# Fewer and reordered transfers ahead of the loop, a cheaper net taken by pairs of tiles, and a loop body of 24 superblocks, in a two-layer graph kernel

## The chip, the cores and the metric

The kernel runs on one core of a Trainium2 chip. The time is that of the device for one execution, in microseconds, median of several runs; lower is better. TensorE (PE) multiplies matrices, VectorE (DVE) and ScalarE (ACT) work on tiles, GpSimd (POOL) fills constants and issues the indirect gathers, SyncE (SP) issues most plain transfers. Each engine runs its own program and waits on semaphores.

## The reference

There are N = 12500 nodes with 128 features and E = 400000 edges sorted by destination, each with 96 attributes and a type.

```
h   = relu(layernorm(x))
alp = tbl[type] + tbl[type_mirrored]            # tbl = alpha, entry 0 set to 0
x1  = x + segment_sum((h @ W0)[src] * alp, dst) + bias
h   = relu(layernorm(x1))
agg = mean of edge_attr over the edges with src = node   # N x 96
z   = relu([h, agg] @ W1 + b1) @ W2 + b2
z   = z * sigmoid(z @ Wa + ba)
out = x1 + relu([h, z] @ W3 + b3) @ W4 + b4
```

`type_mirrored` is the list of types with its first and second T = 193750 entries exchanged.

## The kernel before

**Sizes.** The edges are cut into NS = 125 lists of SB = 3200, one per superblock, each of J = 25 tiles of 128 edges, in Q = 5 groups of 5. The nodes are cut into 125 tiles of TN = 100.

**Preparation.** The kernel first normalizes `x` and stores the result to `h_d` (four stores of 1.6 MB, each behind its part of the work, SP L560). It makes keys out of `src` and an edge number, and tags out of destination and the two types (`t_l`, `t2_l`, VectorE L1358 to L1373). Then VectorE sorts them in five parts (`sort`, L1403 to L1414): part 0 within each list, part 1 across pairs of lists, parts 2 to 4 over five large groups. ScalarE copies what a stage leaves in place (L1128, L1131), and each stage waits for it. Between parts 0 and 1 lists are exchanged by 32 transfers (`PAIRING`, L1066, L1068), and five `deal` transfers (L1073) lay out the groups. While parts 2 to 4 run, the weights `alp` of the edges are looked up from the types: `onehots` (L1489) and `products` (L1499) on VectorE, table products and sums on TensorE, in 16 batches of at most 8 lists, two halves each. The results go through HBM and come back as `alp_pk` (turned by TensorE) and `alp_st` (loaded turned, L1149).

**Staged and picked lists.** The pattern `PPPPSPPS` gives two of every eight lists as "staged" (S). For each of these 31 lists GpSimd gathers 25 tiles of `h_d` rows by `src` while the preparation runs (L686), and SP stores them to `gat_d` (L580), from where the loop loads them. The gathers of one list wait for the stores of the list before, since they share one buffer. The gathers begin when `h_d` is stored, `src_st` is loaded, and the types are stored (`s_lhst`):

```python
            gp.wait_ge(s_hst, 16 * 7)
            gp.wait_ge(s_srct, 16 * NSP)
            ...
                    else:
                        gp.wait_ge(s_lhst, 32)
```

Picked lists (P) are sorted by source; in the loop their rows are picked out of a loaded window by products with one-hot tiles.

**Main loop.** In each superblock TensorE runs for every group q: `window_b` (L797, 5 products of gathered edge attributes with a one-hot), `pick` (L811, 15 or 16 products, picked lists only) and `scatter` (L828, 5 products). An fp32 product is two instructions. The 25 tiles of edge attributes of a superblock are gathered by GpSimd (L700) into `ring`, after one index copy (L693); a slot is used again when the window product of the superblock before has read it (`s_bmm`), so GpSimd is at most one superblock ahead. Three superblocks behind, `net` treats one tile of 100 nodes in eight stages spread over the five groups (TensorE L837 to L882, with evictions by ScalarE L1175 to L1194 and VectorE L1623 to L1652). TensorE, ScalarE and VectorE run a body of 8 superblocks (`BODY`) in a loop; GpSimd's loop has 2. After the last superblock three tiles of the net are left. SP's loop loads windows of `h_d`, rows and staged tiles ahead.

Of the kernel before, what the change touches and what calls it, by code (L numbers as in the profile page):

```python
# [58 lines left out]
def gnn_program(nc, x, src, dst, edge_attr_96, edge_type_201, L0_gnn_weight, L0_gnn_alpha, L0_gnn_bias,  # L59
# [4 lines left out]
    ds = bass.ds  # L64
# [38 lines left out]
    BODY = PER * (1 + PER % 2)  # L103
# [30 lines left out]
    with ctx:  # L134
# [13 lines left out]
        alp_d = [nc.dram_tensor("alp_staged", (NST, SB), fp32), nc.dram_tensor("alp_picked", (NPK, SB), fp32)]  # L148
        lo_n, hi_n = nc.dram_tensor("lo_n", (NS, SB), u8), nc.dram_tensor("hi_n", (NS, SB), u8)
        lo_ns, hi_ns = nc.dram_tensor("lo_ns", (NS, SB), u8), nc.dram_tensor("hi_ns", (NS, SB), u8)  # L150
        srt = [nc.dram_tensor(f"sorted_{k}", (NPK, SB), u8) for k in range(4)]
# [20 lines left out]
        ones1 = sb("ones1", [1, P])  # L172
        bias_row = sb("bias_row", [1, D])
# [13 lines left out]
        b4 = sb("b4", [P, 1])  # L187
# [21 lines left out]
        dst_st, alp_st = (kept[:, k0 + k * NST * J:k0 + (k + 1) * NST * J] for k in range(2))  # L209
        k1 = k0 + 2 * NST * J  # L210
        dst_pk, alp_pk = (kept[:, k1 + k * NPK * J:k1 + (k + 1) * NPK * J] for k in range(2))
        dst_st_i = dst_st.bitcast(i32)
        t_l, t2_l = (kept[0:NS, k * SB:(k + 1) * SB].bitcast(i32) for k in range(2))
        assert 2 * SB <= k0 + NST * J
# [35 lines left out]
        lo8, hi8 = (area[0:NS, k:k + SB // 4].bitcast(u8) for k in (27200, 28000))  # L250
# [19 lines left out]
        def alp_row(lists, c0, c1):  # L270

            a0, a1 = CHUNKS[c0][0], CHUNKS[c1][0] + CHUNKS[c1][1]
            if c1 < 4:
                return alp_pk[0:lists, a0:a1]
            if c0 == 4 and c1 == 4:
                return alp_st[0:lists, 0:512]
            return area[0:lists, 21504 + a0 - 2560:21504 + a1 - 2560]
        alp_list = area[0:NPK, 22400:25600]
# [8 lines left out]
        gcol_i = [dst_st[:, k * J:(k + 1) * J].bitcast(i32) for k in range(3)]  # L287
        gcol, gv = [alp_st[:, k * J:(k + 1) * J] for k in range(2)], [dst_pk[:, k * J:(k + 1) * J] for k in range(2)]
# [20 lines left out]
        x1_t = sb("x1_t", [TN, D])  # L309
        h_t = sb("h_t", [TN, D])  # L310
        hT = sb("hT", [D, TN])
        cnt1 = sb("cnt1", [TN, 1])
        rcnt = sb("rcnt", [TN, 1])
        agg_t = sb("agg_t", [TN, FE])
        aT = sb("aT", [FE, TN])
        z1 = sb("z1", [P, MH, TN])
        z2 = sb("z2", [P, MH, TN])
        att = sb("att", [P, TN])
        h2 = sb("h2", [P, MH, TN])
        z3 = sb("z3", [P, MH, TN])  # L320
        yT = sb("yT", [P, TN])
        y_t = sb("y_t", [TN, D])
# [19 lines left out]
        s_base = sem("s_base")  # L342
        s_srct = sem("s_srct")
# [40 lines left out]
        s_alpd = [sem(f"s_alpd{k}") for k in range(2)]  # L384
# [27 lines left out]
        s_run0 = sem("s_run0")  # L412
# [24 lines left out]
        s_x1 = sem("s_x1")  # L437
        s_nrm2 = sem("s_nrm2")
# [14 lines left out]
        s_yp = sem("s_yp")  # L453
        s_yT = sem("s_yT")
# [32 lines left out]

        PAIRING = []
        for r in range(PER):
            at = r if PAT[r] == "P" else r - 1  # L490
            at -= MINE[at] % 2
            PAIRING.append((r, (at, at + 1), 1 if PAT[r] == "S" else r - at))
        upto = lambda l, r: l + PER * (times(r) - 1) + 1
        N_SRTST = 2 + 4 * NPP
# [16 lines left out]
        BATCHES, FROM = [], []  # L511
        for m, r in enumerate(STAGED):
            l0 = sum(times(x) for x in STAGED[:m])
            for v in range(0, times(r), 8):
                BATCHES.append((0, l0 + v, min(8, times(r) - v)))
                FROM.append((v * PER + r, PER))
        for l0 in range(0, NPK, 8):
            BATCHES.append((1, l0, min(8, NPK - l0)))
            FROM.append((l0, 1))
# [3 lines left out]
        ROW_PIECES = [(0, 3), (4, 4), (5, 6)]  # L523
# [6 lines left out]
        def _(sp):  # L530
            flat = lambda t: t.rearrange("a b -> (a b)")
# [16 lines left out]
            with nc.allow_non_contiguous_dma(reason="one index per list"):  # L548
                for r in range(PER):
                    first = r if HEAD[r] else r - 1  # L550
                    sp.dma_start(pair0_i[r:NS:PER, :], bass.AP(dst.tensor, first * SB, [[PER * SB, times(r)], [1, 1]])
                                 ).then_inc(s_base, 16)
            sp.wait_ge(s_swap, 48)
            sp.dma_start(t2_l, swap_d.rearrange("(s i) -> s i", i=SB)).then_inc(s_t2, 16)
# [7 lines left out]

            sp.wait_ge(s_lh8, 2)
            sp.dma_start(lo_n[:, :], lo8).then_inc(s_lhst, 16)
            sp.dma_start(hi_n[:, :], hi8).then_inc(s_lhst, 16)
# [6 lines left out]
            for r in STAGED:  # L572
                sp.dma_start(three(dst_st_i)[:, MINE[r]:NST:NSP, :], staged(dst, r)).then_inc(s_dstt, 16)
# [1242 lines left out]
```

## Time and profile before

| | |
|---|---|
| median of 3 runs | 5770.26 us (5766.65 to 5780.14) |
| profiled execution | 5772.19 us, of which the trace's span is 5770.4 us |
| TensorE busy | 4485.4 us (78%) |
| VectorE busy | 4281.0 us (74%) |
| GpSimd busy | 4235.4 us (73%) |
| ScalarE busy | 1848.2 us (32%) |
| first gather of `h_d` rows | 188.0 us |
| first gather of edge attributes | 1568.5 us |
| end of the span | 5770.4 us |

The preparation fills the span up to about 1570 us; the main loop is the rest. Busy times leave out waits, register and semaphore instructions and the issue of transfers.

### The profile page before, as it was taken

The page shows a single profiled execution, that of the slowest core. Times are in us where ns is not written, and L with a number is a line of the kernel's source. Part 1 is how long each engine was busy: PE and PEld are TensorE (multiplying, and loading weights), DVE is VectorE, ACT ScalarE, POOL GpSimd, SP SyncE. Part 2 cuts the span into 40 slices and gives each one's busy share as a digit, 9 for nine tenths or more (in the row PEclk, how much of TensorE's full clock was granted, in tenths as well). Part 3 has the DMA queues.
Part 4 walks back from the last instruction along what each step waited for, and adds up shares of the span by engine and source line. Part 5 has one row for each costly group of instructions (what it writes and reads, how often), then busy time and mean ns, then how long its engine had stood idle before and what let it go on. Part 6 is the DMA issues. An engine that isn't in the chain of part 4 may idle for free.

```text
span 5770.4 us, 119158 instructions
## 1 busy us (share of the span) xinstructions
PE 4485.4 (78%) x33449; PEld 4138.7 (72%) x33449; DVE 4281.0 (74%) x9612; ACT 1848.2 (32%) x4192; POOL 4235.4 (73%) x4047
## 2 busy tenths in 40 slices
PE   0000000589599999999999999999999999999998
PEld 0000000122299999999999999999999999999997
DVE  4999987799576777777777677777767776777774
ACT  2443322222123333333333333333333333333333
POOL 0588888888777777777777777777777777777773
PEclk9999999899799999999999999999999999999998
DMA  4222223445476676777676776767776767767672
GB/s 122 90 66 71 73 88 107 146 135 147 128 234 202 199 219 201 218 201 215 182 228 187 207 213 199 217 199 217 202 216 180 229 186 207 211 198 218 202 227 82
DMA packets 654145, 1020.18 MB, mean 177 GB/s; under 512 B 148944, under 2 KB 455374, under 8 KB 651319
## 3 DMA queue, kind: packets, MB, share of 16 engines
q1 hardware_dynamic: 477458, 753.56, 40.3%
q0 software_dynamic: 124800, 204.64, 16.6%
q10 hardware_dynamic: 51170, 53.63, 3.1%
q8 instruction: 302, 4.95, 0.3%
q14 instruction: 415, 3.40, 0.2%
HBM read 935.90 MB, written 72.96 MB: 175 GB/s over the span
## 4 chain that ended last, share of the span: by engine, by line
PE 65%; POOL 20%; issue 6%; DVE 3%; SPq 2%; ACT 2%; DMA 1%; DVEq 0%; POOLq 0%; ACTq 0%
PE bank L811 28%; POOL area L686 20%; PE bank L828 16%; PE bank L797 11%; PE bank L870 3%; PE bank L857 2%; DVE area L1596 1%; PE bank L850 1%; PE bank L849 1%; SPq L547 1%; PE bank L877 1%; ACT L1187 1%; PE bank L863 1%; DMA hi_n<-area 1%; PE bank L838 1%
## 5 line engine op out<-in xcount | busy, mean ns | idle before, releaser
L700 POOL DMA_INDIRECT area<-in_edge_attr,idx_b x3125 | 3054.5, 977 | 1046.7 <-issue 891.0
L1596 DVE TENSOR_SCALAR area<-bank,rel_t,alp_t 128x224 f32<-128x224 f32 (+1 forms) x3125 | 1285.8, 477 | 735.1 <-PE bank L828 731.2
L811 PE MATMUL bank<-area 128*128 128x128 f32 x14476 | 1718.7, 277 | 7.4 <-DMA area<-h_d 6.5
L811 PEld LDWEIGHTS bank<-area 128*128 128x128 f32 x14476 | 1673.1, 194 | 10.5 <-DMA area<-h_d 6.8
L686 POOL DMA_INDIRECT area<-h_d,src_st x775 | 1143.5, 1475 | 417.1 <-issue 235.9
L828 PE MATMUL bank<-area 128*128 128x224 f32 (+1 forms) x6250 | 1162.1, 334 | 0.0
L828 PEld LDWEIGHTS bank<-area 128*128 128x128 f32 x6250 | 1039.4, 191 | 5.6
L797 PE MATMUL bank<-area 128*97 128x128 f32 x6250 | 805.2, 277 | 95.2 <-issue 47.1
L1575 DVE TENSOR_SCALAR area<-area,win_p 128x640 f32<-128x640 f32 (+1 forms) x1410 | 679.0, 536 | 209.7 <-PE bank L811 200.6
L724 PE MATMUL bank<-ident,area 125*128 125x125 f32 x25 | 6.1, 433 | 1052.9 <-DVE area L1454 1051.4
L797 PEld LDWEIGHTS bank<-area 128*97 128x97 f32 x6250 | 731.7, 168 | 103.5 <-issue 88.7
L724 PEld LDWEIGHTS bank<-ident,area 125*128 125x128 f32 x25 | 4.5, 188 | 1054.2 <-issue 1051.4
L1224 ACT ACTIVATE area<-bank 128x384 f32<-128x384 f32 (+1 forms) x940 | 407.2, 436 | 1047.0 <-PE bank L811 1040.1
L1564 DVE TENSOR_TENSOR area<-bank,kept 128x640 f32<-128x640 f32 x625 | 510.7, 817 | 25.6 <-issue 21.9
L1128 ACT ACTIVATE area<-area 125x3200 f32<-125x3200 f32 x90 | 258.3, 2870 | 539.2 <-DVE area L1414 475.1
L1404 DVE TENSOR_TENSOR area<-area 125x1536 f32<-125x1536 f32 (+38 forms) x231 | 263.0, 1139 | 13.4 <-DMA area<-area 5.8
L1405 DVE TENSOR_TENSOR area<-area 125x1536 f32<-125x1536 f32 (+38 forms) x231 | 262.7, 1137 | 0.0
L738 PE MATMUL bank<-area,table 128*128 128x512 f32 (+5 forms) x448 | 215.0, 626 | 60.4 <-DVE area L1489 56.7
L738 PEld LDWEIGHTS bank<-area,table 128*128 128x128 f32 (+2 forms) x448 | 87.7, 207 | 199.0 <-issue 135.3
L1209 ACT ACTIVATE acc_t<-area 128x100 f32<-128x100 f32 x125 | 35.8, 286 | 560.6 <-DVE area L1617 347.9
L1412 DVE COPY_PREDICATED area<-area 125x800 f32<-125x800 int32 (+35 forms) x126 | 200.7, 1593 | 17.4 <-ACT area L1128 16.9
L1131 ACT ACTIVATE area<-area 125x1 f32<-125x1 f32 (+14 forms) x333 | 98.9, 348 | 319.5 <-DVE area L1405 258.7
(166 smaller groups left out, 4545.3 us busy)
## 6 DMA issues: line engine op xcount, KB each, us to landing
area<-h_d SPq DMA_DIRECT2D x2162, 192.0 KB
area<-rows_d SPq DMA_DIRECT2D x470, 320.0 KB
area<-in_edge_attr,idx_b POOLq DMA_INDIRECT x3125
gat_d<-area SPq DMA_DIRECT2D x155, 320.0 KB, 2.4
area<-gat_d SPq DMA_DIRECT2D x155, 320.0 KB
area<-h_d SPq DMA_DIRECT2D x188, 256.0 KB
area<-sorted ACTq DMA_DIRECT2D x44, 400.0 KB
area<-h_d,src_st POOLq DMA_INDIRECT x775, 3.3
```

The lines of the kernel that those rows point to most:

```text
L686: gp.indirect_dma_start(stage[:, j, :], None, h_d[:, :], bass.IndirectOffsetOnAxis(ap=src_st[:, n:n + 1], axis=0)).then_inc(s_stg[q], 16)
L700: gp.indirect_dma_start(ring[:, j, 0:FE], None, edge_attr_96[:, :], bass.IndirectOffsetOnAxis(ap=idx_b[b][:, j:j + 1], axis=0)).then_inc(s ...
L738: nc.tensor.matmul(bank[n_u % 4][0:used, 0:size], table[0:used, 0:used], ohl[0:used, at:at + size], start=True, stop=True).then_inc(s_u, 1)
L797: last = nc.tensor.matmul(BK[par][0:FC, 0:W], ring[:, j, 0:FC], ohb[par][:, k, :], start=k == 0, stop=k == Q - 1)
L811: last = nc.tensor.matmul(GB[half][:, kk * P:(kk + 1) * P], ohs[q % 2][:, at:at + P], hwin[q][:, at_win(q, k) + c, :], start=c == 0, stop= ...
L828: last = nc.tensor.matmul(SK[:, 0:wide], picked, ohd[par][:, k, 0:wide], start=HEAD[r] and q == 0 and k == 0, stop=(PAT[r] == "S" or not H ...
L1224: nc.scalar.activation(gsb[q % 2][:, k0:k1, :], GB[half][:, 0:(k1 - k0) * P].rearrange("p (k f) -> p k f", f=D), ACT.Copy).then_inc(s_gev, 1)
L1404: nc.vector.tensor_tensor(places(keys, 1 - b, at + start, dims), below, above, ALU.min)
L1405: last = nc.vector.tensor_tensor(places(keys, 1 - b, at + start + k, dims), below, above, ALU.max)
L1564: nc.vector.tensor_tensor(ohb[par], IO[:, 0:W].unsqueeze(1).to_broadcast([P, G, W]), rel_all[:, ds(s * J + q * Q, Q)].unsqueeze(2).to_broa ...
L1575: last = nc.vector.tensor_scalar(ohs[q % 2][:, at:at + (hi - lo) * P], tiles_at(lo, hi), win_p[:, c:c + 1], None, ALU.is_equal)
L1596: last = nc.vector.tensor_scalar(ohd[par][:, k, 0:wide], IO[:, 0:wide], rel_t[b][:, j:j + 1], alp_t[b][:, j:j + 1], ALU.is_equal, ALU.mult)
```

## The change

Preparation: `swap_d` leaves the front of SP's queue, since `t2_l` is now loaded in seven pieces straight from the types (`MIRROR`). `pair0_i` is loaded ahead of the types. `base_i` comes by way of a small `base_d`. The 13 parameter loads and 24 table loads move from ScalarE's queue to SP's, behind the `h_d` stores. Storing the types (`lo8`, `hi8`), the `deal` transfers and the load of `dst_st` become steps of ScalarE beside part 1 of the sort (`aside`), and the gathers of `h_d` rows wait for them no more. GpSimd clears `akey` before the gathers. The pairing takes 24 transfers, in front of the keys' store; the sorted types are stored by 4 transfers for 24; the weights of all lists go through one `alp_d` and are turned by TensorE, staged lists being read in a strided order by `onehots` and `products`.

Net: the bias is added to `x_t` by VectorE (`net0`) and no longer by a product. The counts come out of a product with `cnt_row` already spread over 96 partitions, and the mean is taken in place without a transpose. The last product has `z3` as the stationary side, so that its result needs no transpose, and `b4` is added to `x1_t` by VectorE. Stages 2 to 6 run once for two tiles (200 columns), in every second superblock. The body of the loops becomes `3 * PER` = 24.

```diff
-    BODY = PER * (1 + PER % 2)
+    BODY = 3 * PER
...
-            sp.dma_start(swap_d[0:T], edge_type_201[T:2 * T]).then_inc(s_swap, 16)
-            sp.dma_start(swap_d[T:2 * T], edge_type_201[0:T]).then_inc(s_swap, 16)
-            sp.dma_start(swap_d[2 * T:E], edge_type_201[2 * T:E]).then_inc(s_swap, 16)
-            sp.dma_start(t_l, edge_type_201.rearrange("(s i) -> s i", i=SB)).then_inc(s_tl, 16)
             sp.dma_start(dst_l, dst.rearrange("(s i) -> s i", i=SB)).then_inc(s_dl, 16)
-                sp.dma_start(base_i[:, :], bass.AP(dst.tensor, 0, [[0, P], [SB, NS], [1, 1]])).then_inc(s_base, 16)
+                for r in range(PER):
+                    first = r if HEAD[r] else r - 1
+                    sp.dma_start(pair0_i[r:NS:PER, :], bass.AP(dst.tensor, first * SB, [[PER * SB, times(r)], [1, 1]])
+                                 ).then_inc(s_pair0, 16)
+            sp.dma_start(t_l, edge_type_201.rearrange("(s i) -> s i", i=SB)).then_inc(s_tl, 16)
+            for to, end, of in MIRROR:
+                while to < end:
+                    l, c = divmod(to, SB)
+                    lists = 1 if c or end - to < SB else (end - to) // SB
+                    n = min(SB - c, end - to)
+                    sp.dma_start(t2_l[l:l + lists, c:c + n],
+                                 edge_type_201[of:of + lists * n].rearrange("(s i) -> s i", s=lists)
+                                 ).then_inc(s_t2, 16)
+                    to, of = to + lists * n, of + lists * n
...
-            sp.wait_ge(s_swap, 48)
-            sp.dma_start(t2_l, swap_d.rearrange("(s i) -> s i", i=SB)).then_inc(s_t2, 16)
...
             gp.wait_ge(s_hst, 16 * 7)
+            gp.memset(akey[0][0:NS, :], 0.0).then_inc(s_zero, 1)
             gp.wait_ge(s_srct, 16 * NSP)
...
-                    else:
-                        gp.wait_ge(s_lhst, 32)
...
-                    nc.tensor.matmul(N0[0:TN, 0:D], acc_t[:, :], w0[:, :], start=True, stop=False)
-                    nc.tensor.matmul(N0[0:TN, 0:D], ones1[0:1, 0:TN], bias_row[:, :], start=False, stop=True)
-                    nc.tensor.transpose(N0[0:TN, 384:384 + FC], accb_t[:, :], ident[0:FC, 0:FC]).then_inc(s_accp, 1)
+                    nc.tensor.matmul(N0[0:TN, 0:D], acc_t[:, :], w0[:, :], start=True, stop=True)
+                    nc.tensor.matmul(N0[0:FE, 384:384 + TN], cnt_row[:, :], accb_t[:, :], start=True, stop=True
+                                     ).then_inc(s_accp, 1)
...
-                    nc.tensor.transpose(N0[0:FE, 256:256 + TN], agg_t[:, :], ident[0:TN, 0:TN]).then_inc(s_tp, 1)
...
+                    for hh in range(tiles):
+                        for c in range(MH):
+                            last = nc.tensor.matmul(N1[0:TN, hh * D:(hh + 1) * D], z3[:, c, hh * TN:(hh + 1) * TN],
+                                                    w4[:, c, :], start=c == 0, stop=c == MH - 1)
+                    last.then_inc(s_yt, 1)
-                if stage == 7:
-                    pe.wait_ge(s_yT, t + 1)
-                    nc.tensor.transpose(N0[0:TN, 0:D], yT[:, :], ident[:, :]).then_inc(s_yt, 1)
...
+                    if with_net and i % 2 == 0 and q in EARLY:
+                        net_pair(p, EARLY[q])
...
+            def aside(m):
+                if m == 0:
+                    act.wait_ge(s_keyst, 16)
+                    for g in range(G):
+                        act.dma_start(key[0][g * J:(g + 1) * J, :].rearrange("q (a r) -> q a r", r=P),
+                                      keys_d[g * J:(g + 1) * J, :].rearrange("a (q r) -> q a r", r=P)
+                                      ).then_inc(s_deal, 16)
+                if m == 1:
+                    act.wait_ge(s_lh, 2)
+                    nc.scalar.activation(lo8, t_l, ACT.Copy).then_inc(s_lh8, 1)
+                if m == 2:
+                    nc.scalar.activation(hi8, t2_l, ACT.Copy).then_inc(s_lh8, 1)
+                if m == 3:
+                    act.wait_ge(s_lh8, 2)
+                    act.dma_start(lo_n[:, :], lo8).then_inc(s_lhst, 16)
+                    act.dma_start(hi_n[:, :], hi8).then_inc(s_lhst, 16)
...
+            def net0(t):
+                dve.wait_ge(s_x, t * 16 + 16)
+                nc.vector.tensor_tensor(x_t[:, :], x_t[:, :], bias_bc[0:TN, :], ALU.add).then_inc(s_xb, 1)
...
+                nc.vector.tensor_tensor(aT[:, hh * TN:(hh + 1) * TN], accb_t[0:FE, :], rcnt[:, :], ALU.mult).then_inc(s_agg, 1)
```

## Rows read from the trace of the kernel before

**Rows 1.** The page: busy times, chain that ended last, two of the costliest groups.

```profile
PE 4485.4 (78%) x33449; PEld 4138.7 (72%) x33449; DVE 4281.0 (74%) x9612; ACT 1848.2 (32%) x4192; POOL 4235.4 (73%) x4047
...
PE 65%; POOL 20%; issue 6%; DVE 3%; SPq 2%; ACT 2%; DMA 1%; DVEq 0%; POOLq 0%; ACTq 0%
...
L700 POOL DMA_INDIRECT area<-in_edge_attr,idx_b x3125 | 3054.5, 977 | 1046.7 <-issue 891.0
...
L1575 DVE TENSOR_SCALAR area<-area,win_p 128x640 f32<-128x640 f32 (+1 forms) x1410 | 679.0, 536 | 209.7 <-PE bank L811 200.6
```

**Rows 2.** Edge gathers, line 700: durations in ns, then what ended GpSimd's idle time.

```profile
L700 POOL DMA_INDIRECT area<-in_edge_attr,idx_b x3125: 938/944/1497, 1568.5 to 5699.8; - x196
...
  issue: 891.0, 2923
  PE bank L797: 78.7, 113
  POOL idx_b L693: 77.0, 89
```

**Rows 3.** Timeline of PE at two heads of its loop, eight superblocks apart.

```profile
2900.64 2.45 PE L797 MATMUL bank<-area 128*97 128x128 f32 x10 [4.62 <-issue]
...
3165.62 2.45 PE L797 MATMUL bank<-area 128*97 128x128 f32 x10 [4.54 <-issue]
```

**Rows 4.** Timeline of POOL in the preparation (start, length, instruction, idle before).

```profile
1.17 2.79 POOL L653 IOTA area<- 125x3200 int32 x1
...
188.01 2.27 POOL L686 DMA_INDIRECT area<-h_d,src_st  x1 [181.22 <-DMA hi_n<-area]
...
1521.55 3.82 POOL L686 DMA_INDIRECT area<-h_d,src_st  x1 [0.30 <-issue]
```

**Rows 5.** Gathers of `h_d` rows, line 686: min/median/max ns, first and last start.

```profile
L686 POOL DMA_INDIRECT area<-h_d,src_st x775: 940/1332/6807, 188.0 to 1566.4; - x194
```

**Rows 6.** Timeline of DVE in the preparation.

```profile
51.77 4.93 DVE L1309 BATCH_NORM_STATS2 st<-area 125x6 f32<-125x128 f32 x25 [4.43 <-DMA area<-in_x]
...
133.27 3.49 DVE L1366 SCALAR_TENSOR_TENSOR area<-kept,area 125x3200 f32<-125x3200 int32 x1 [3.21 <-DMA kept<-swap_d]
...
1521.16 3.39 DVE L1533 TENSOR_TENSOR kept<-kept,group_f 128x3100 int32<-128x3100 int32 x1
...
1556.31 0.14 DVE L1552 TENSOR_SCALAR general<-worst 1x1 int32<-1x1 f32 x1
```

**Rows 7.** Timeline of PE at the loop's start, in the last superblock and behind it.

```profile
1576.26 2.32 PE L797 MATMUL bank<-area 128*97 128x128 f32 x10 [20.30 <-DVE area L1564]
...
5709.05 1.25 PE L797 MATMUL bank<-area 128*97 128x128 f32 x10
...
5731.11 0.72 PE L837 MATMUL bank<-w,acc_t 128*100 128x128 f32 x2 [0.47 <-DVE y_t L1652]
...
5749.86 0.72 PE L837 MATMUL bank<-w,acc_t 128*100 128x128 f32 x2 [0.47 <-DVE y_t L1652]
```

**Rows 8.** DMA issues of the first 200 us: size and median us to landing.

```profile
src_st<-in_src SPq DMA_DIRECT2D x1, 187.5 KB, 4.7
```

**Rows 9.** Timeline of PE in one picked superblock, instructions of the net and their neighbours.

```profile
3172.16 0.46 PE L838 MATMUL bank<-bias_row,ones 1*100 1x128 f32 x2
3172.55 0.29 PE L839 MATMUL bank<-ident,accb_t 97*100 97x97 f32 x1
3172.68 1.26 PE L797 MATMUL bank<-area 128*97 128x128 f32 x10
...
3184.53 2.06 PE L828 MATMUL bank<-area 128*128 128x224 f32 x10
3186.42 1.03 PE L857 MATMUL bank<-z,w 128*128 128x100 f32 x8
3187.29 1.25 PE L797 MATMUL bank<-area 128*97 128x128 f32 x10
```

**Rows 10.** Busy time by stretch, at a head of TensorE's loop; granted clock before DMA share.

```profile
3155.00:3175.00 20.00, 15.39 (x120) 14.67 (x120) 15.18 (x46) 6.47 (x16) 15.38 (x16) 0.91 0.81 229
```

More of the change, by code:

```diff
@@ L272, in alp_row @@
             a0, a1 = CHUNKS[c0][0], CHUNKS[c1][0] + CHUNKS[c1][1]
[L273 to L278, printed above, removed]
+            return alp_all[0:lists, a0:a1] if c1 < 6 else area[0:lists, 21504:21504 + a1 - a0]
+        alp_list = area[0:NS, 22400:25600]
         accg = area[:, 6400:6400 + AC]
@@ L383, in gnn_program @@
         s_lrow = sem("s_lrow")
-        s_alpd = [sem(f"s_alpd{k}") for k in range(2)]
+        s_alpd = sem("s_alpd")
         s_alpt = sem("s_alpt")
@@ L437, in gnn_program @@
         s_x1 = sem("s_x1")
+        s_xb = sem("s_xb")
         s_nrm2 = sem("s_nrm2")
@@ L505, in packed @@
             return out_dims, size
[L511 to L519, printed above, removed]
+        BATCHES = [(PAT[r], r + PER * v, min(8, times(r) - v)) for r in STAGED + PICKED for v in range(0, times(r), 8)]
         CHUNKS = [(c, min(512, SB - c)) for c in range(0, SB, 512)]
@@ L548, in _ @@
             with nc.allow_non_contiguous_dma(reason="one index per list"):
[L549 to L552, printed above, removed]
-            sp.wait_ge(s_swap, 48)
-            sp.dma_start(t2_l, swap_d.rearrange("(s i) -> s i", i=SB)).then_inc(s_t2, 16)
+                sp.dma_start(base_d[:, :], bass.AP(dst.tensor, 0, [[0, 1], [SB, NS]])).then_inc(s_base, 16)
             sp.wait_ge(s_zero, 1)
@@ L1001, in _ @@
-            act.wait_ge(s_const, 12)
-            act.wait_ge(s_lh, 2)
-            nc.scalar.activation(lo8, t_l, ACT.Copy).then_inc(s_lh8, 1)
-            nc.scalar.activation(hi8, t2_l, ACT.Copy).then_inc(s_lh8, 1)
             def look(n):
-                half, l0, lists = BATCHES[n]
-                names = (lo_n, hi_n, lo_ns, hi_ns) if half == 0 else srt
+                kind, l0, lists = BATCHES[n]
+                names = (lo_n, hi_n, lo_ns, hi_ns) if kind == "S" else srt
                 for k in range(4):
@@ L1024, in store_weights @@
             def store_weights(n):
-                half, l0, lists = BATCHES[n]
+                kind, l0, lists = BATCHES[n]
                 act.wait_ge(s_lrow, (n + 1) * NC)
@@ L1158, in next_x, with store_y, net @@
                 act.dma_start(x_t[:, :], x_v[ds(t + 1, 1), :, :].rearrange("o n f -> (o n) f")).then_inc(s_x, 16)
-            def store_y(t):
+            def store_y(t, hh):
                 act.wait_ge(s_y, t + 2)
-                act.dma_start(out[ds(t * TN, TN), :], y_t[:, :]).then_inc(s_out, 16)
-            def net(t, part, last=False):
+                act.dma_start(out[ds(t * TN, TN), :], y_t[hh][:, :]).then_inc(s_out, 16)
+            def net(t, p, hh, part, tiles, last=False):
+                n = tiles * TN
                 if part == 1:
@@ L1190, in net @@
+                    act.wait_ge(s_lp, p + 1)
+                    nc.scalar.activation(att[:, 0:n], N1[:, 0:n], ACT.Sigmoid, bias=ba[:, :]).then_inc(s_att, 1)
+                if part == 4 and tiles:
+                    act.wait_ge(s_z3p, p + 1)
                     for m in range(MH):
-                        nc.scalar.activation(z3[:, m, :], N0[:, m * P:m * P + TN], ACT.Relu, bias=b3[:, m:m + 1]
+                        nc.scalar.activation(z3[:, m, 0:n], N0[:, m * 256:m * 256 + n], ACT.Relu, bias=b3[:, m:m + 1]
```

455 lines of the change are left out of this document (243 added, 212 removed).

## The prediction

> **What bounds the kernel now.** I read the page first. TensorE is busy 78% of the span, GpSimd 73%, VectorE 74%, and the chain that ended last gives TensorE 65% and GpSimd 20% [rows 1]. That looks like a main loop bound by TensorE behind a preparation bound by GpSimd. The second half is right, the first only barely so, and that decides this case.
>
> In the loop every superblock needs 25 gathers of edge rows (L700). One keeps GpSimd for 0.977 us in the mean [rows 1], and before the next it is idle for 891.0 / 2923 = 0.305 us, which the profile calls issue: a fixed price, no wait [rows 2]. So 25 gathers cost at least 32.0 us. GpSimd's real waits come out of the same group. It waited for TensorE 113 times, 78.7 us in all. The index copy at the head of a superblock makes an ordinary gap of 77.0 / 89 = 0.865 us, and 125 - 89 = 36 such gaps are booked on TensorE. Take off 36 x 0.865 and 77 x 0.305 and 24 us of true waiting are left, in 4132 us between the first edge gather (1568.5) and the end of the last (5699.8 + 0.9). GpSimd alone would thus take 4108 us, 32.9 us a superblock or 263.0 us for eight. TensorE's loop, eight superblocks long, comes round every 3165.62 - 2900.64 = 265.0 us [rows 3]. Both are full; making TensorE faster gains the 24 us and then meets GpSimd.
>
> The preparation is the chain of 775 gathers of `h_d` rows (L686), 31 staged lists of 25. It starts at 188.0, after 181.2 us of waiting for the store of `hi_n` [rows 4], and runs without pause to the first edge gather. The same instruction takes 0.94 us at best, 1.33 in the median and 6.8 at worst [rows 5]. The long ones lie under VectorE's big instructions: one of 3.82 us at 1521.55 [rows 4] lies under L1533, 3.39 us from 1521.16 [rows 6]. From 188.0 to 1568.5 are 1380.5 us for 775, 1.78 each, against 0.94 + 0.305 = 1.25 undisturbed: VectorE stretches this chain by about 410 us. The other chain, sort and weights on VectorE, has its flag at 1556.31 [rows 6], and TensorE's first product of the loop is at 1576.26 [rows 7].
>
> **The change, part by part: preparation.** Before, SP's order put three `swap_d` copies, `base_i` and `src_st` ahead of `pair0_i`, `t2_l` and the `h_d` stores, and the gathers also waited for `lo_n` and `hi_n`. `t2_l` was used at 133.27 [rows 6]; behind it came four stores of 1.6 MB and two of a quarter of that, and the gathers began at 188.0 [rows 4]: 4.5 units in 54.7 us, 12.1 us each on this queue.
>
> New order: the four loads of `x` end as before (last used at 51.77 [rows 6]), then `src`, `dst` and `t_l`, 3 x 12.1, to 88. `t2_l` comes in seven pieces; it is one unit, so at most 12 us, and at the least the 4 us that a third of it needs if its 60-row pieces use more engines; I take 8, to 96. `src_st` landed in 4.7 us where nothing stood ahead [rows 8]: 101. Four stores of `h_d`, 48.5 us: 149.5. ScalarE no longer issues the parameters but they now follow these stores on SP, so they don't delay them. GpSimd first clears `akey`, 125x3200; its iota of that shape took 2.79 us [rows 4]; 2 to 6 is possible since VectorE is sorting, I take 2.8. First gather at 152.5 instead of 188.0: **-35.5 us** (-25 to -42).
>
> Does that reach the end of the chain? The stretch depends on how much VectorE work lies under the gathers. VectorE's sort began after 133.27 plus two 3.5 us instructions, some 45 us before the gathers; now it waits for `t2_l` at 96 to 100 and begins at about 105, 47 us before them. So the overlap is the same to a few us, and I carry the 35.5 over whole. Two bounds: SP has 37 parameter issues, a wait for `base_d`, `base_i` and three `swap_d` copies ahead of its first stage store. It is needed when the first list of 25 has been gathered, 45 us after the start, at 197. Blocked until the `h_d` stores drain at 149.5 and with some 40 us of issues left it would just be there; at the worst 10 us late. The other bound is the moved shifts and VectorE's strided reads of the types in the eight staged halves, which can lengthen or shorten the overlap by 10.
>
> The sort chain gets shorter in more places (24 pair copies for 32, 4 stores of `srt` for 24, no `alp_st` loads), and longer in one: ScalarE now issues the five deal transfers while VectorE waits for its tag copy. All of it costs and gains nothing in the sum, covered by the gathers. If the chain gained nothing at all, its flag at 1556 would come some 23 us after GpSimd's first edge gather at 1533. GpSimd needs TensorE's first product only 33 us after its own start, when slots are to be used again; it came 7.7 us after [rows 2, 7]. Nothing is lost even then.
>
> **The loop.** Per tile, TensorE issues 32 instructions of 100 columns in the middle of the net, 8 taking 0.87 us from start to start, so 0.109 each; 10 of 224 columns take 1.89, 0.189 each [rows 9]. Between them 200 columns are about 0.17, so a pair costs 32 x 0.17 = 5.4 instead of 7.0 us: 0.8 a tile. The bias product goes (0.39), two transposes go (0.1 each, as L839's 0.13), the count product adds 0.1 [rows 9]. Sum 1.3 us a superblock, 10 per eight. The body of 24 leaves one pause of 4.6 us at its head where there were three [rows 3], and around each the granted clock falls to 0.91 of 20 us [rows 10], 1.8 us lost: 2/3 x 6.4 = 4.3 per eight. TensorE's round becomes 265 - 14 = 251 against GpSimd's 263. So of these 14 us only the wait that GpSimd had is worth anything: **-24 us**, bounds 0 and -24.
>
> GpSimd's own 263 could change by VectorE's new instructions in SBUF: bias onto `x_t`, `b4` onto `x1_t`, the mean in `aT`. They have 96 to 128 columns; by L1533's 3.39 us for 3100 [rows 6] that is 0.14 us each, and with a start of as much again 0.28, three to a tile. The gathers' whole stretch in the loop is (977 - 944) ns x 3125 = 103 us [rows 1, 2], beside 679 us of L1575 alone [rows 1]. At that rate 125 x 0.85 us add 16 us; other instructions that already leave fit against it, and I take 0, bounds 0 and +16.
>
> **The end.** The last gather ended at 5700.7 and TensorE took that window at 5709.05 [rows 2, 7], 8.3 us later; on GpSimd's heels it needs about 3.3, a landing: **-5**. Then three tiles of the net stand alone, 5749.86 - 5731.11 = 18.75 us each [rows 7]. About 5 of it is the part up to `hT`. Now that part comes three times, and the rest (13.7, less 2 for the product, eviction and transpose that go) once for a pair, some 5 longer, and once alone: 15 + 16.7 + 11.7 = 43.4 for 56.2: **-13**.
>
> Sum: -35.5 - 24 - 5 - 13 = -77.5 against the span of 5770.4, that is 5693. The profiled execution took 5772.2 and the median of three is 5770.3, so I add nothing: **5693 us**. Two kernels less than 0.2% (12 us) apart count as the same.
>
> **A rule weighed.** The Trainium skill, "SBUF — State Buffer", section "Who interferes with whom", says that a VectorE instruction with two SBUF inputs contends with a GpSimd instruction that reads SBUF. All three new ones are such. The trace agrees for L1533, which has two inputs in SBUF [rows 4, 6].
>
> **The rivals.**
> 1. *The new VectorE instructions block the gathers in full.* Under L1533 a gather lost 3.82 - 0.94 = 2.9 us to an instruction of 3.4, 0.85 us a us. At that rate 125 x 0.85 x 0.85 = 90 us are added to GpSimd's chain: 5693 + 90 = 5783, slower. It is worse than no change once it passes 77 us. Against it: the small stretch of the loop as a whole. The rule above would make this the outcome. 6%.
> 2. *TensorE stays the slower one.* When gathers run late in the short staged superblocks TensorE idles, the clock falls each time as at the loop's head, and the pair's longer evictions stand in one of the two staged superblocks of every eight. If this eats the 12 us in hand per eight, the loop gains nothing: 5693 + 24 + 5 = 5722. 12%.
> 3. *The gathers start no earlier,* because SP's queue is held up elsewhere or the stage stores come late: 5693 + 35 = 5728. 10%.
> 4. *GpSimd's pace was TensorE's after all,* its 0.305 us being a hidden wait: then the loop gains 14 us per eight, 125 / 8 x 14 = 219 instead of 24: 5498. Against it: L686 shows the same gap where nobody can hold it up. 3%.
> 5. *The preparation gains more than its start,* since the sort ends earlier and strided reads hold GpSimd less: 5675 or a little below. 12%.
> 6. *Hardly any effect,* several halves of these together: 5760 to 5782. 4%.
>
> My forecast has 53%, its own range is 5680 to 5712. Low 5664 takes in case 5, high 5732 takes in cases 2 and 3. Faster 0.90, same 0.04, slower 0.06.
>
> **What would show it.** The first L686 at 150 to 156 and the first edge gather at 1526 to 1540; the last edge gather 4100 to 4120 us after it, with almost no wait for TensorE, and TensorE waiting for the edge gathers in staged superblocks; five pauses at the loop's head instead of fifteen; the end some 52 us after the last gather. Wrong would be: a mean of L700 above 0.99 us (case 1), TensorE still without waits (case 2), a first gather near 188 (case 3).

## The result, and the profile after

| | median us | runs | ratio to before, 95% |
|---|---|---|---|
| before (same chip) | 5774.69 | 5766.65 to 5780.14 | |
| after | 5738.84 | 5733.89 to 5744.03 | 0.9939 [0.9922, 0.9956] |
| after, run again later | 5733.18 | 5726.00 to 5739.33 | 0.9923 [0.9910, 0.9937] |

The change makes the kernel faster by 36 us, or 42 in the second measurement. The forecast was 5693, 77 us below the kernel before, with a range up to 5732: the result lies 46 us above the forecast, and about half of the gain did not come.

The page of the changed kernel, busy times, chain that ended last and the groups of the two gathers:

```profile
PE 4353.4 (76%) x31090; PEld 4029.6 (70%) x31090; DVE 4426.5 (77%) x9803; ACT 1538.5 (27%) x3359; POOL 4262.7 (74%) x4048
...
PE 47%; POOL 34%; issue 14%; DMA 2%; ACT 1%; DVE 1%; SPq 0%; POOLq 0%; DVEq 0%; ACTq 0%
...
L705 POOL DMA_INDIRECT area<-in_edge_attr,idx_b x3125 | 3065.0, 981 | 1022.4 <-issue 906.8
...
L691 POOL DMA_INDIRECT area<-h_d,src_st x775 | 1155.8, 1491 | 236.1 <-issue 236.1
...
L802 PE MATMUL bank<-area 128*97 128x128 f32 x6250 | 821.5, 280 | 183.7 <-DMA area<-in_edge_attr,idx_b 146.9
```

The chain's share of GpSimd with its issue gaps rose from 26% to 48% [rows 1]. The idle time before the edge gathers fell by 24.3 us, from 1046.7 to 1022.4: just the real waits that the prediction found. But a gather now takes 981 ns and not 977: busy time rose from 3054.5 to 3065.0. TensorE, for its part, now waits 146.9 us for edge rows. So the roles are exchanged as forecast, and part of the gain is gone on the way.

The group of the edge gathers by source line, and GpSimd's timeline in the preparation:

```profile
L705 POOL DMA_INDIRECT area<-in_edge_attr,idx_b x3125: 940/944/1814, 1552.5 to 5671.6; - x196
...
  issue: 906.8, 2975
  POOL idx_b L698: 95.9, 111
  PE bank L802: 19.7, 39
who waited for it (us, times):
  PE bank L802: 146.9, 79
```

```profile
156.72 2.76 POOL L682 MEMSET area<- 125x3200 f32 x1 [149.92 <-DMA h_d<-area]
159.65 1.31 POOL L691 DMA_INDIRECT area<-h_d,src_st  x1 [0.17 <-issue]
```

GpSimd is a single chain from its first gather of `h_d` rows to its last gather of edge rows. So every kernel here can be cut into four pieces that add up to its span: until the first gather of `h_d` rows starts; from there to the end of the last of them; the edge gathers, first start to last end; the rest. Between the second and the third lie 1.1 us, the first index copy (0.3 without the copy; 5.9 in the kernel with both improvements and a body of 8, whose first indices come later than its last gather of `h_d` rows). "Stretch" is what the gathers of a piece take above 0.944 us each, the median of an edge gather. All of it is summed from GpSimd's instructions in each profiled execution; for the edge gathers it is the busy time in the page less 3125 x 0.944 us, in the changed kernel 3065.0 - 2950.0.

| kernel | until first | `h_d` gathers (stretch) | edge gathers (stretch) | rest | span |
|---|---|---|---|---|---|
| before | 188.0 | 1379.4 (412) | 4132.3 (105) | 69.6 | 5770.4 |
| after | 159.7 | 1391.7 (424) | 4120.0 (115) | 59.6 | 5732.1 |
| difference | -28.4 | +12.3 | -12.3 | -10.0 | -38.3 |
| predicted | -35.5 | 0 | -24 | -18 | -77.5 |
| before, body 24 | 187.5 | 1378.4 (411) | 4126.2 (122) | 71.2 | 5764.4 |
| after, body 8 | 158.8 | 1390.1 (423) | 4122.4 (120) | 57.5 | 5729.8 |
| net alone | 188.2 | 1382.0 (414) | 4123.4 (118) | 55.6 | 5750.3 |
| preparation alone | 158.8 | 1390.8 (423) | 4128.5 (106) | 70.9 | 5750.2 |
| after, again | 158.8 | 1385.9 (418) | 4128.3 (123) | 58.5 | 5732.5 |
| after, types read plain | 158.8 | 1383.4 (416) | 4111.1 (109) | 57.4 | 5711.9 |
| before, 24 gathers | 187.7 | 1390.8 (423) | 4110.3 (110) | 77.6 | 5767.5 |
| after, 24 gathers | 159.9 | 1390.3 (423) | 3952.3 (108) | 64.0 | 5567.6 |
| 112+13 rows | 94.7 | 1411.1 (444) | 4117.9 (115) | 56.0 | 5680.8 |
| indices on ScalarE | 159.0 | 1386.5 (419) | 4035.7 (133) | 58.6 | 5640.2 |
| both | 96.4 | 1407.3 (440) | 4037.8 (135) | 56.1 | 5603.4 |
| both, body 24 | 96.4 | 1414.2 (447) | 4037.5 (135) | 60.9 | 5609.4 |

### The profile page after: what moved, and what is told of

Its sections match the earlier page's. It is cut to its first block, busy times and chain, and to the rows that moved or that the text cites. A ratio compares the mean times of both kernels' runs of the same rounds, so it can differ in the third digit from the quotient of the medians.

```text
span 5732.1 us, 112999 instructions
## 1 busy us (share of the span) xinstructions
PE 4353.4 (76%) x31090; PEld 4029.6 (70%) x31090; DVE 4426.5 (77%) x9803; ACT 1538.5 (27%) x3359; POOL 4262.7 (74%) x4048
## 4 chain that ended last, share of the span: by engine, by line
PE 47%; POOL 34%; issue 14%; DMA 2%; ACT 1%; DVE 1%; SPq 0%; POOLq 0%; DVEq 0%; ACTq 0%
PE bank L816 21%; POOL area L691 20%; POOL area L705 14%; PE bank L833 12%; PE bank L802 8%; DMA area<-in_edge_attr,idx_b 2%; PE bank L882 2%; PE bank L869 1%; PE bank L861 1%; PE bank L862 1%; PE bank L890 1%; PE bank L875 0%; PE bank L844 0%; ACT L1205 0%; PE bank L846 0%
## 5 line engine op out<-in xcount | busy, mean ns | idle before, releaser
L705 POOL DMA_INDIRECT area<-in_edge_attr,idx_b x3125 | 3065.0, 981 | 1022.4 <-issue 906.8
L816 PEld LDWEIGHTS bank<-area 128*128 128x128 f32 x14476 | 1681.9, 194 | 7.7 <-DMA area<-h_d 7.1
L691 POOL DMA_INDIRECT area<-h_d,src_st x775 | 1155.8, 1491 | 236.1 <-issue 236.1
L833 PEld LDWEIGHTS bank<-area 128*128 128x128 f32 x6250 | 1063.5, 194 | 7.7 <-DVE area L1633 7.1
L802 PE MATMUL bank<-area 128*97 128x128 f32 x6250 | 821.5, 280 | 183.7 <-DMA area<-in_edge_attr,idx_b 146.9
L802 PEld LDWEIGHTS bank<-area 128*97 128x97 f32 x6250 | 752.7, 169 | 213.2 <-issue 152.2
L1614 DVE TENSOR_SCALAR area<-area,win_p 128x640 f32<-128x640 f32 (+1 forms) x1410 | 678.5, 536 | 192.5 <-PE bank L816 186.7
L743 PE MATMUL bank<-area,table 128*128 128x512 f32 (+3 forms) x448 | 218.3, 633 | 112.4 <-DVE area L1524 103.5
L743 PEld LDWEIGHTS bank<-area,table 128*128 128x128 f32 (+1 forms) x448 | 88.8, 211 | 253.5 <-issue 149.9
L1433 DVE COPY_PREDICATED area<-area 125x800 f32<-125x800 int32 (+35 forms) x126 | 200.7, 1592 | 24.3 <-ACT area L1145 23.8
L1435 DVE COPY_PREDICATED area<-area 125x800 f32<-125x800 int32 (+35 forms) x126 | 201.0, 1598 | 0.0
```

Source lines behind the costliest of these rows:

```text
L691: gp.indirect_dma_start(stage[:, j, :], None, h_d[:, :], bass.IndirectOffsetOnAxis(ap=src_st[:, n:n + 1], axis=0)).then_inc(s_stg[q], 16)
L705: gp.indirect_dma_start(ring[:, j, 0:FE], None, edge_attr_96[:, :], bass.IndirectOffsetOnAxis(ap=idx_b[b][:, j:j + 1], axis=0)).then_inc(s ...
L743: nc.tensor.matmul(bank[n_u % 4][0:used, 0:size], table[0:used, 0:used], ohl[0:used, at:at + size], start=True, stop=True).then_inc(s_u, 1)
L802: last = nc.tensor.matmul(BK[par][0:FC, 0:W], ring[:, j, 0:FC], ohb[par][:, k, :], start=k == 0, stop=k == Q - 1)
L816: last = nc.tensor.matmul(GB[half][:, kk * P:(kk + 1) * P], ohs[q % 2][:, at:at + P], hwin[q][:, at_win(q, k) + c, :], start=c == 0, stop= ...
L833: last = nc.tensor.matmul(SK[:, 0:wide], picked, ohd[par][:, k, 0:wide], start=HEAD[r] and q == 0 and k == 0, stop=(PAT[r] == "S" or not H ...
```

## The experiments

### Who sets the loop's pace: the body of 24, and 24 gathers of 25

The body of the main loop alone, in each direction:

```diff
 before:  BODY = PER * (1 + PER % 2)   ->  BODY = 3 * PER
 after:   BODY = 3 * PER               ->  BODY = PER
```

> The kernel before with nothing changed but the loop body, 24 superblocks for 8. Theory (GpSimd's edge gathers set the loop's pace): the ten pauses less only remove the 24 us that GpSimd waited for TensorE, so 5745 to 5752 us against 5775, and the edge gathers then follow each other without a wait for TensorE. Rival (TensorE sets the pace): ten pauses and clock dips of 6.4 us each go, 5710 us.

Measured 5768.31, ratio 0.9986 [0.9976, 0.9996]. Less than either theory gave. GpSimd's idle time before its gathers is down to the floor in this kernel too:

```profile
L700 POOL DMA_INDIRECT area<-in_edge_attr,idx_b x3125 | 3072.1, 983 | 1022.5 <-issue 902.0 <-POOL idx_b L693 79.5 <-PE bank L797 41.0
```

The 24.2 us of waits went (1046.7 to 1022.5) and 17.6 us of longer gathers came (3054.5 to 3072.1). That is with the old net, with none of the new VectorE instructions in it.

> The changed kernel with the old body of 8 superblocks. Theory (GpSimd sets the pace): TensorE has 12 us in hand per eight superblocks, ten more pauses fit into it, 5739 to 5745 us. Rival (TensorE sets the pace): 64 us more, 5803 us.

Measured 5727.67, ratio 0.9915 [0.9899, 0.9932]: 11 us under the first theory's window and far from the second's, and no sign that the longer body gains anything once the net is cut.

One gather fewer in each superblock, in both kernels (its row of the ring is zero, so the sums over edge rows are not the reference's):

```diff
-                    for k in range(Q):
+                    for k in range(Q - (q == Q - 1)):
                         j = q * Q + k
                         gp.indirect_dma_start(ring[:, j, 0:FE], ...
```

> The changed kernel with 24 edge gathers a superblock instead of 25 (the 25th tile of edge attributes is left at zero). Theory (GpSimd sets the pace): GpSimd's loop falls by 125 x 1.286 = 161 us, TensorE's 251 us per eight superblocks then comes near, so 5580 to 5620 us. Rival (TensorE sets the pace): 5739 us as before.

> The kernel before with 24 edge gathers a superblock instead of 25 (the 25th tile of edge attributes is left at zero). Both theories: TensorE's round of 265.0 us for eight superblocks stays, so 5760 to 5775 us, and GpSimd waits some 150 us for TensorE. If it fell by more than 30 us, TensorE's round would itself have been held up by GpSimd. Together with the kernel that leaves out the same gathers after the change it gives what the change is worth to TensorE when GpSimd does not cover it: 14 us per eight superblocks, 219 in all, were worked out.

Measured 5572.78, ratio 0.9653 [0.9637, 0.9669], for the changed kernel and 5768.12, ratio 0.9986 [0.9976, 0.9995], for the old one. The same GpSimd work taken away is worth 160 to 166 us in one and 7 in the other. The edge gathers of each by source line, old kernel first:

```profile
  issue: 843.1, 2724
  PE bank L797: 238.3, 207
  POOL idx_b L693: 59.5, 69
```

```profile
  issue: 858.6, 2817
  POOL idx_b L698: 85.6, 99
  PE bank L802: 40.8, 84
```

In the old one GpSimd just waits longer for TensorE, and eight superblocks still take 264.3 us in the mean. In the changed one the time for eight falls from 263.7 to 253.0 in the mean, and waits all but stay away: GpSimd sets the pace, and TensorE's own round is 253 or below (251 was predicted).

### The parts by themselves

The net's edits put into the kernel before, and, in the other kernel, the preparation's; the loop's body 8 in both.

> The kernel before with the change to the net alone (fewer products, tiles by pairs), main loop of 8 superblocks, preparation as before. Theory: the loop goes at GpSimd's own pace with or without TensorE's spare time, 263.5 to 264.5 us for eight superblocks, so from the first edge gather to the last it takes 4119 to 4127 us (4132 before), and the three tiles at the end save 11 to 12: a span of 5747 to 5758 (up to 12 more if the gathers of h take 1392 instead of 1380, as they did in one run of unchanged preparation). Rival, the prediction's own sum: all of GpSimd's 24 us of waits come off, 5 at the hand-over and 13 at the end: 5728.

> The kernel before with the change to preparation alone (order and number of transfers, the deal, the weights of staged superblocks turned as they are read), net and main loop as before. Theory A: the first gather of h starts at 157 to 162 instead of 188, and the chain of gathers of h is 1390 to 1394 us long because the batches of staged types are now read turned: a span of 5750 to 5758, and its stretch above 0.944 us a gather is over 420 us, while the kernel with the net's change alone shows 410 to 412. Theory B: the length of that chain (1378 to 1393) varies from build to build with no regard to this edit: the order of the two kernels is as likely the other way, and this one may end at 5742. The prediction's own sum for this part: 35.5 off, 5735.

Measured 5752.25, ratio 0.9959 [0.9945, 0.9973], for the net and 5749.06, ratio 0.9951 [0.9937, 0.9964], for the preparation: 24 and 28 us. Together 52, against 48 of the changed kernel with a body of 8, so the parts add within what can be measured. Both spans lie where their first theories had them. That the edit makes the chain of `h_d` gathers longer does not follow from it: it is 1390.8 us in the kernel with the preparation alone, and just as long in the old kernel with 24 gathers, whose preparation is the old one. The groups of the edge gathers, net alone and then preparation alone:

```profile
L696 POOL DMA_INDIRECT area<-in_edge_attr,idx_b x3125 | 3068.1, 982 | 1022.4 <-issue 907.1 <-POOL idx_b L689 97.6 <-PE bank L793 17.7
```

```profile
L709 POOL DMA_INDIRECT area<-in_edge_attr,idx_b x3125 | 3055.8, 978 | 1041.5 <-issue 892.5 <-POOL idx_b L702 78.7 <-PE bank L806 70.3
```

The net alone has no waits and 3068.1 us of gathers; the preparation alone has still 19 us of waits and 3055.8. With 25 gathers a superblock this is so in every kernel: where GpSimd still waits for TensorE the stretch is 105 or 106 us, where it does not it is 109 to 135. But two things weaken the pattern. A mere repeat of one kernel moves the stretch by 8 us, as the next experiment shows. And the old kernel with 24 gathers waits most of all, yet its 3000 gathers have 110 us, 0.037 each against 0.033 with 25.

### The changed kernel again

> The changed kernel once more, unaltered, its loop of 24 superblocks, beside the kernel before, to set it against the same kernel with a loop of 8, which ran at a ratio of 0.9915 (0.9899 to 0.9932). Theory A: the body of 24 costs nothing and gains nothing here, since TensorE's stalls at the loop's head are no longer what GpSimd waits for: 0.9915 to 0.993. Theory B: the body of 24 costs some 10 us: 0.9935 to 0.9945.

Measured 5733.18, ratio 0.9923 [0.9910, 0.9937]: theory A, since this interval and that of the body of 8 (0.9915) overlap. The longer body neither gains nor costs anything that shows. The repeat shows something else: the same kernel, and its edge gathers took 4128.3 us, not 4120.0 (stretch 123, not 115), its `h_d` gathers 1385.9, not 1391.7.

### The turned reading of the staged types

```diff
-                return a.rearrange("v (p j) -> v j p", j=J) if BATCHES[n][0] == "S" else in_tiles(a)
+                return in_tiles(a)
```

> The changed kernel with a loop of 8 superblocks, in which the one-hot tables and products of the staged batches read the types in the order in which they lie, as before the change, instead of turned with a stride of 25 bytes. What it leaves out is that turning: the staged superblocks get their weights in another order of edges. Theory A: the turned reading makes VectorE's instructions longer and the gathers of h beside them too: the stretch of those gathers above 0.944 us falls from 422 to 410 to 416, and the time from 5727.7 to 5716 to 5722. Theory B: the stretch has its own variation from build to build (411, 414 and 423 were seen with the old preparation): it stays at 418 to 424 and the time at 5724 to 5731.

Measured 5721.93, ratio 0.9908 [0.9893, 0.9923]. VectorE's one-hot tables of the types, changed kernel first, then this one:

```profile
L1524 DVE TENSOR_SCALAR area<-area,low_p 128x3200 f32<-128x3200 uint8 (+1 forms) x32 | 92.9, 2904 | 11.1 <-DMA area<-hi_ns 10.4 <-DMA area<-sorted 0.6
```

```profile
L1524 DVE TENSOR_SCALAR area<-area,low_p 128x3200 f32<-128x3200 uint8 (+1 forms) x32 | 60.2, 1880 | 9.6 <-DMA area<-hi_ns 9.6
```

The turning costs VectorE 32.7 us here. The mean of 2904 ns hides two kinds: only the 8 staged ones of the 32 are turned, and these took 5.95 to 5.96 us each, the others 1.88 to 2.01. The stretch of the `h_d` gathers is 416 and the time 5721.93, both in theory A's window, but the repeat of the changed kernel had 418 by itself. Of the 17.9 us between the two profiled spans, 6.7 lie in the `h_d` gathers and 11.3 in the edge gathers, beside which nothing was changed. How much of the 12 us the reading costs thus stays open.

### Two improvements

The transfers of 125 rows (x, src, dst, types, the stores of `h_d`) in two pieces, and the index copy moved from GpSimd to ScalarE, where it is made one superblock ahead:

```diff
+            parts = ((0, 112), (112, NS))
             for k in range(4):
-                sp.dma_start(lnx[:, ...], xl[:, ...]).then_inc(s_xl[k], 16)
+                for a, b in parts:
+                    sp.dma_start(lnx[a:b, ...], xl[a:b, ...]).then_inc(s_xl[k], 16)
```

```diff
             def gathers(s, b):
-                gp.tensor_copy(idx_b[b][:, :], id_all[:, ds(s * J, J)]).then_inc(s_idxb, 1)
                 gp.wait_ge(s_idxb, s + 1)
...
             def frame(s, i, v, emit, carry=True, flushed=True):
+                nc.scalar.activation(idx_b[1 - r][:, :], id_all[:, ds((s + 1) * J, J)], ACT.Copy).then_inc(s_idxb, 1)
```

> The changed kernel with a loop of 8 superblocks (5727.7 us), and each transfer of 125 rows (x, src, dst, the types, the stores of h) cut into one of 112 and one of 13 rows. Theory: transfers of 125 rows keep 5 of the 16 DMA engines busy (share 0.31 while they alone run), those of 112 rows all 16; the four stores of h then land some 25 to 40 us sooner, the first gather of h starts at 118 to 135 instead of 159, and the sort starts sooner too; the time falls by 24 to 40 us, to 5688 to 5704. Rival: the share is set by something else (the memory's side, or SyncE's issue): the first gather moves by under 8 us and the time stays at 5720 to 5728. Second rival: the gathers of h start sooner, but the sort's chain, which ended 24.8 us ahead of them, becomes what the loop waits for: 5700 to 5706.

Measured 5683.33, ratio 0.9839 [0.9826, 0.9853]: 44 us below the same kernel without the split, more than expected. Busy time by stretch (columns as in [rows 10], the last two being the DMA engines' busy share and GB/s), changed kernel first:

```profile
20.00:40.00 20.00, 0.00 (x0) 0.00 (x0) 9.87 (x83) 4.44 (x12) 0.00 (x0) 1.00 0.31 133
...
110.00:130.00 20.00, 0.00 (x0) 0.00 (x0) 19.97 (x8) 2.87 (x1) 0.00 (x0) 1.00 0.33 140
```

```profile
20.00:40.00 20.00, 0.00 (x0) 0.00 (x0) 16.66 (x118) 14.64 (x39) 0.00 (x0) 1.00 1.01 231
...
70.00:80.00 10.00, 0.00 (x0) 0.00 (x0) 9.93 (x4) 0.00 (x0) 0.00 (x0) 1.00 0.83 335
```

The share of 0.31 is 5 of 16 engines, both for the loads of x and for the stores of `h_d`; cut at 112 rows all are busy and the rate of the loads goes from 133 to 231 GB/s, that of the stores from 140 to 335 (70 to 80 us). The Trainium skill, "DMA: Bandwidth & Descriptors", section "Why a DMA increments its semaphore by 16 and not by 1", gives the rule: the transfer is spread over the largest number of engines, up to 16, that divides the slowest dimension of both its sides. For 125 that is 5 and for 112 it is 16; the trace agrees.

GpSimd's first gather, with the SyncE queue ahead of it:

```profile
91.78 2.77 POOL L689 MEMSET area<- 125x3200 f32 x1 [84.98 <-DMA h_d<-area]
94.71 1.60 POOL L698 DMA_INDIRECT area<-h_d,src_st  x1 [0.17 <-issue]
```

```profile
23.91 38.32 SPq L547 DMA_DIRECT2D src_st<-in_src  x2
```

The first gather starts 64 us earlier and 44 are left at the end (49 between the profiled spans), since the `h_d` gathers take 21 us more. They now lie beside more of the sort, which begins at 81.02, 14 us before the first gather and no longer 53; that this is the cause was not tested. SyncE stands 38.32 us at the two issues of `src_st`, while the DMA engines are at a share near 1: the second issue ends 1.2 us before the first transfer lands, so most of it is waiting for what is ahead and not the issues' own price.

> The changed kernel with a loop of 8 superblocks (5727.7 us), and the copy of each superblock's 25 gather indices made by ScalarE one superblock ahead instead of by GpSimd. Theory: GpSimd's own time sets the loop's pace, and the copy with its wait is 0.78 us of it in each of 125 superblocks: the loop gets 85 to 100 us shorter, eight superblocks take 257 to 258.5 instead of 264, and the time is 5628 to 5643. Rival 1: TensorE takes over at 261 or above, the gain is under 50 us: 5680 or more (the kernel with 24 gathers went at 252.3 to 254, which speaks against it). Rival 2: ScalarE's copy comes late and GpSimd waits for it at the head of each superblock: 5700 or more.

Measured 5648.71, ratio 0.9779 [0.9766, 0.9793]: 79 us below, some 6 us short of the theory's window. The edge gathers and ScalarE's copies:

```profile
L704 POOL DMA_INDIRECT area<-in_edge_attr,idx_b x3125 | 3083.5, 987 | 952.6 <-issue 915.7
...
L1260 ACT ACTIVATE idx_b<-kept 128x25 int32 (+1 forms) x125 | 28.1, 226 | 693.2 <-DVE area L1669 472.7
```

Idle time and copies fell by 1022.4 - 952.6 = 70 and 32 us, the gathers took 14 to 19 us more (3083.5 against 3069.6 with a body of 8 and 3065.0). Again the stretch pays back part of what GpSimd saves (120 to 133).

> The changed kernel with a loop of 8 superblocks, its 125-row transfers cut into 112 and 13 rows, and the gather indices copied by ScalarE: both improvements together. Theory: one acts on when the loop starts, the other on its pace, so the two gains add: 5727.7 less 44.4 less 79.0 gives 5604, 5595 to 5613. Rival: with gathers of edges that come sooner and faster, TensorE or VectorE becomes the limit: over 5620.

> The kernel with both improvements, with a loop of 24 superblocks instead of 8. Theory A: GpSimd sets the pace, the stalls at the loop's head are hidden: within 6 us of the kernel with a loop of 8. Theory B: now that GpSimd is quicker, TensorE's stall of some 4 us at each head shows again in part, and the longer body gains 10 to 25 us.

Measured 5601.49, ratio 0.9700 [0.9687, 0.9713], with a body of 8, and 5604.14, ratio 0.9700 [0.9687, 0.9713], with one of 24. The gains add, and the body is indifferent once more. This is the best kernel of the study, 174 us below the old one and 132 below the changed one.

## Why the prediction was wrong, step by step

**What bounds the kernel.** Right. GpSimd's waits were 24 us and all of them went; TensorE's round fell to 253 or below; GpSimd's did not.

**The loop, -24.** This is the step that failed, together with the next. The sentence was that of TensorE's 14 us per eight "only the wait that GpSimd had is worth anything: -24 us", with the gathers' own stretch left as it was. Measured were -12.3 and, in the repeat, -4.0. The waits are gone, but the stretch went from 105 to 115 and 123. The prediction had allowed 0 to +16 for it and taken 0, on the ground of three new VectorE instructions. The bound was about right and the ground mostly wrong: with the old net and a body of 24 the stretch is 122, without any of them. GpSimd's and VectorE's instructions, laid side by side over the whole loop, show where it lies, by the gathers that overlap one of VectorE's one-hots of the sources (L1575 and L1580, L1614 and L1619 after):

| kernel | gathers beside a one-hot | their stretch | stretch of all others |
|---|---|---|---|
| before | 936 | 101.8 | 2.7 |
| after | 963 | 109.6 | 5.4 |
| after, again | 951 | 113.2 | 9.7 |
| before, body 24 | 959 | 119.3 | 2.8 |

So these one-hots carry nearly all of the stretch in every kernel, and most of its growth. Of the three new instructions only the addition of `b4` (L1690) shows at all: the 58 gathers of the changed kernel that meet it and no one-hot carry 3.3 us, most of them in common with the product for a pair of tiles just before it (L1686, 72 gathers with 3.5 us). Why about as many gathers lose more to the same one-hots is not shown. That a GpSimd which no longer stands still meets them at other moments fits the kernels with 25 gathers, but not the old one with 24, which waits most and has more stretch a gather than with 25; and part is what a repeat varies by, 8 us.

**The gathers of `h_d` rows, unchanged.** The second step that failed: "the overlap is the same to a few us, and I carry the 35.5 over whole". They took 12.3 us longer, 6.5 in the repeat. The kernels with the new preparation have 1386 to 1392 us (1383 with types read plain, 1407 to 1414 where they start earlier still); with the old one it is 1378, 1379 and 1382, but 1390.8 in the one with 24 gathers, whose gathers of `h_d` rows have the same work. What failed in the sentence is the sameness: VectorE was busy for 1216.6 us beside these gathers before and for 1259.4 after, by the turned reading (1208.9 with types read plain), although the sort now has 53 us of lead on them and not 44. But the length also varies with no such edit, by 12 us among the kernels with the old preparation; how much is the edit's is open. The bound of 10 that the prediction named was nearly large enough.

**The first gather, -35.5.** Measured -28.4. The sum came to 101 for the first store of `h_d` and it was issued at 101.46. The queue of SyncE:

```profile
49.71 23.53 SPq L534 DMA_DIRECT2D kept<-in_edge_type  x7
73.28 25.71 SPq L541 DMA_DIRECT2D src_st<-in_src  x2
...
101.46 9.31 SPq L549 DMA_DIRECT2D h_d<-area  x4
110.81 10.88 SPq L552 DMA_DIRECT2D w<-in_L_gnn_weight  x1
```

The transfers came as worked out: VectorE took `t2_l` at 99.29, where I had 96, and `src_st` landed at 101.8, where I had 101. What I had not seen is that SyncE itself stands at these issues, 24 and 26 us, until shortly before the transfers land; no run shows that it cost anything here, since the stores were issued as `src_st` landed. The four stores landed at 156.72, 55.3 us after their issue, instead of 48.5: this is the term that was 7 us short. In the ten us from 100 on the DMA engines moved 53 GB/s, in the ten after it 137, so the time is missing at the stores' start. GpSimd's clearing was right, 2.76 for 2.8.

**The other chain at no cost.** Right. VectorE's flag and what it waited for next:

```profile
1530.66 0.14 DVE L1591 TENSOR_SCALAR general<-worst 1x1 int32<-1x1 f32 x1
1555.58 0.54 DVE L1598 MEMSET area<- 128x576 f32 x1 [24.78 <-DMA gat_d<-area]
```

The flag is 25.65 us earlier than before [rows 6] and then stands 24.78 us behind the last store of staged rows: that gain is hidden by the gathers, as the prediction had it.

**The hand-over, -5, and the end, -13.** PE's first of the three tiles in the kernel before, then its last window and the three tiles after:

```profile
5712.90 0.46 PE L837 MATMUL bank<-w,acc_t 128*100 128x128 f32 x2 [0.92 <-ACT accb_t L1210]
```

```profile
5681.70 1.26 PE L802 MATMUL bank<-area 128*97 128x128 f32 x10
...
5685.98 0.46 PE L844 MATMUL bank<-w,acc_t 128*100 128x128 f32 x2 [1.03 <-ACT accb_t L1228]
...
5713.02 0.63 PE L844 MATMUL bank<-w,acc_t 128*100 128x128 f32 x2
...
5728.64 1.17 PE L890 MATMUL bank<-w,z 128*100 128x128 f32 x4 [0.67 <-ACT z L1209]
```

The last gather ends at 5672.5 and TensorE takes its window 9.2 us later, neither 3.3 nor the old 8.3: the pair's stages now lie between the last superblock's windows, with ScalarE's and VectorE's answers to wait for (read off the timeline, not tested). So the -5 was no gain. From 5685.98 to the end are 46.1 us, against 57.5 from 5712.90 before: -11 for the -13. All of the rest after the last gather together is -10.0 for the -18, with a body of 8 -12.1.

**The rivals.** None of them came. The first, full blocking by the new instructions, would have shown as a mean gather above 0.99 us, and it was 0.981; the Trainium skill's rule ("SBUF — State Buffer", "Who interferes with whom") speaks of instructions with two inputs in SBUF, and that clause would have made this the outcome; the loop's trace does not bear that size out. The same section says that a `tensor_scalar` can take the shared ports too, in its two-port modes; L1614 is one, and there the trace agrees that it and the gathers disturb each other, but at 0.11 us a gather and not for the instruction's whole length. Which mode it ran in no trace shows. The second, TensorE staying the slower, falls with the experiment of 24 gathers. What the list lacked was the plain case: each term short by a few us in the same direction. The range let single terms fail whole and not all of them in part: 7 + 12 + 12 + 8 = 39 us, the whole gap between -77.5 and -38.3. The upper end should have taken a part of each bound at once.

## What to carry to other kernels

When another engine becomes the bounding one, don't carry its old durations over: in the seven kernels with 25 gathers, GpSimd's own index copy and no wait left, the edge gathers took 4 to 18 us more than in the kernel before, against 24 us of waits that went. And measure how far a repeat varies before a few us are explained. Look at the DMA share while one kind of transfer runs alone: 0.31 meant 5 engines of 16, and a cut at 112 rows gave 44 us, as much as the whole change that was studied (36 to 48). And once an engine's own time sets the pace, look for what it does besides its main instruction: index copying, (70 + 32) / 125 = 0.8 us a superblock, put on another engine was worth 79 us.

## What the runs showed of the hardware

- Transfers of 125 rows kept the DMA engines at 0.31 to 0.33 and 133 to 140 GB/s; cut into 112 and 13 rows, the loads ran at 1.01 and 231 GB/s, the stores at 0.83 and 335.
- The same two issues of `src_st` held SyncE for 25.7 us in the changed kernel and 38.3 in the one with cut rows. The first took 0.9 and 0.8 us, the second lasted in both until 1.2 us before the first transfer landed: waiting, and not the issue's own price.
- One-hot tables from bytes read with a stride of 25 instead of side by side took 5.95 us instead of 1.88.
- Of the edge gathers, those that overlapped VectorE's 128x640, 128x512 or 128x128 one-hots from SBUF to SBUF (963 of 3125) took 0.11 us more each, all others 0.0025.
- The same program twice: 4120.0 and 4128.3 us of edge gathers, 1391.7 and 1385.9 of `h_d` gathers. The medians of two measurements of it stood 5.7 us apart.
